# Convolution stage of an attention and mixture-of-experts kernel: another order of the work on TensorE, VectorE and ScalarE, row maxima kept in one column, and the batch loop written out

## What was changed

- TensorE's, VectorE's and ScalarE's lists of the convolution stage are put in another order. On TensorE `max_scores` of unit 0 comes after all of `conv(b, 2, ...)` and no longer after two of its four pieces. On VectorE `even_odd` is called by itself instead of inside `turn`, and the zeroing of `acc` (now `clear`) comes early in the stage.
- `mcol` holds one column for each half of a unit instead of 128 columns of which one was filled. `max_row` loads that column as its weights and writes one partition of PSUM; its memset goes.
- Batches 1 to 7 are written out one after the other on every engine, and all their waits are on constants.
- ScalarE's two first `exps` get a further wait each, on `s_rlo`.

```diff
@@ -34,6 +34,11 @@
 YR = 3
 
 
+def first(b):
+
+    return isinstance(b, int) and b == 0
+
+
 def wait(eng, sem, count):
 
     if isinstance(count, int) and count <= 0:
@@ -158,7 +163,7 @@
         wol = a_sb("wol", [P, 2, 2 * C], f32r)
         acc = a_sb("acc", [P, KC, INNER], f32)
         xg = a_sb("xg", [P, TOK], f32)
-        mcol = a_sb("mcol", [P, 2, 2, P], f32r)
+        mcol = a_sb("mcol", [P, 2, 2], f32r)
         negid = a_sb("negid", [P, P], f32r)
         tmp = a_sb("tmp", [P, 2, INNER], f32)
         eg = tmp[:, :, :].rearrange("p a b -> p (a b)")
@@ -415,7 +420,7 @@
                              rt[:, g % 2, :, :]).then_inc(s_sd[g % 2], 16)
 
             def spilled(b, groups):
-                there = 16 * groups if isinstance(b, int) else sp.snap(b * 64 + 16 * groups)
+                there = b * 64 + 16 * groups
                 sp.wait_ge(s_sd[0], there)
                 sp.wait_ge(s_sd[1], there)
 
...
-                ready = 1 if isinstance(b, int) else sp.snap(b + 1)
-                x_next = x_d[nxt, :, :] if isinstance(b, int) else x_d[sp.snap(nxt), :, :]
+                x_next = x_d[nxt, :, :]
...
-                    store_mid(b - 1, sp.snap(b * 2 - 1))
-                    wait(sp, s_mid, sp.snap(b * 32))
-                    wait(sp, s_rt, sp.snap(b + 0))
-                        wait(sp, s_sc[i], sp.snap(b * 16 * KC))
                 sp.dma_start(xt, x_next).then_inc(s_xt, 16)
-            with sp.Fori(1, B) as b:
+            for b in range(1, B):
...
@@ -547,13 +551,12 @@
                 for at in (0, HALFW + NB):
                     nc.gpsimd.memset(f(t[:, :, at:at + HALFW]), 0.0)
             nc.gpsimd.memset(f(ones_sq[:, :]), 1.0).then_inc(s_const, 1)
-            nc.gpsimd.memset(f(mcol[:, :, :, :]), 0.0).then_inc(s_const, 1)
             nc.gpsimd.memset(f(vh[:, :, INNER:VW]), 1.0).then_inc(s_const, 1)
             nc.gpsimd.memset(tmp[:, :, :], 0.0).then_inc(s_acc, 2)
             nc.gpsimd.memset(f(mask[:, :]), 0.0).then_inc(s_const, 1)
             nc.gpsimd.memset(f(xr[0][:, :, :]), 0.0).then_inc(s_const, 1)
             nc.gpsimd.memset(vt[0][:, 0:P], 1.0).then_inc(s_const, 1)
-            pool.wait_ge(s_const, 11)
+            pool.wait_ge(s_const, 10)
             nc.gpsimd.affine_select(out=vt[0][:, 0:P], in_=vt[0][:, 0:P], compare_op=ALU.is_gt, fill=0.0,
                                     base=0, pattern=[[1, P]], channel_multiplier=-1).then_inc(s_tri, 1)
             nc.gpsimd.iota(code[:, :, :], [[-NTOK, 2], [-P, KC]], base=2 * NTOK, channel_multiplier=-1,
@@ -630,7 +633,7 @@
             def batch(b):
                 for g in range(8):
                     rotate(b, g)
-                if isinstance(b, int):
+                if first(b):
                     with pool.Fori(0, HEADS // 2 - 1) as hp:
                         pair(b * UNITS + hp * 8)
                 else:
...
@@ -868,7 +871,7 @@
             def max_row(n, k):
                 wait(pe, s_red, 2 * n + 2)
                 for p in range(2):
-                    last = mm(MX[:, p * P:(p + 1) * P], mcol[:, k % 2, p, :], negid[:, :], True, True)
+                    last = mm(MX[0:1, p * P:(p + 1) * P], mcol[:, k % 2, p:p + 1], negid[:, :], True, True)
                 last.then_inc(s_mt, 1)
 
             def scores(n, k, p, first=None):
@@ -932,46 +935,49 @@
                         values(n, k, p, range(4, KC))
 
             def batch(b):
-                prev = None if isinstance(b, int) else b - 1
+                prev = None if first(b) else b - 1
                 n = b * UNITS
-                for g in range(4):
-                    conv_q(b, g)
+                conv_q(b, 0)
+                conv_q(b, 1)
                 if prev is not None:
                     out_transpose(prev, 0)
+                conv_q(b, 2)
+                conv_q(b, 3)
                 conv(b, 0, 0)
+                if prev is not None:
+                    out_transpose(prev, 1)
                 conv(b, 0, 1)
                 if prev is not None:
                     out_project(prev, 0)
-                    out_transpose(prev, 1)
                 conv(b, 0, 2)
                 conv(b, 0, 3)
                 conv(b, 1, 0)
                 conv(b, 1, 1)
+                conv(b, 1, 2)
                 if prev is not None:
                     out_project(prev, 1)
-                conv(b, 1, 2)
                 conv(b, 1, 3)
                 conv(b, 2, 0)
                 if prev is not None:
                     route_in(prev)
                 conv(b, 2, 1)
+                conv(b, 2, 2)
+                conv(b, 2, 3)
                 if prev is not None:
                     pe.wait_ge(s_xr, b + 0)
                 max_scores(n, 0, 0, b * 384 + 96)
-                conv(b, 2, 2)
+                conv(b, 3, 0)
                 max_scores(n, 0, 1)
-                conv(b, 2, 3)
+                conv(b, 3, 1)
                 max_row(n, 0)
+                conv(b, 3, 2)
+                scores(n, 0, 0, b)
+                max_scores(n + 1, 1, 0)
+                conv(b, 3, 3)
+                scores(n, 0, 1, b)
+                max_scores(n + 1, 1, 1)
                 if prev is not None:
                     pe.wait_ge(s_lg, b + 0)
-                conv(b, 3, 0)
-                max_scores(n + 1, 1, 0)
-                conv(b, 3, 1)
-                conv(b, 3, 2)
-                scores(n, 0, 0, b)
-                conv(b, 3, 3)
-                max_scores(n + 1, 1, 1)
-                scores(n, 0, 1, b)
 
                 def heads_next(hp):
                     return [None, b * 384 + hp * 96 + 96, b * 384 + hp * 96 + 192]
...
@@ -1009,7 +1015,7 @@
             mm(PV[1][:, 80:80 + EXP], ones_row[:, :], rank_row[:, :], True, True).then_inc(t_col, 1)
             pe.wait_ge(s_wTlo, len(setup))
             batch(0)
-            with pe.Fori(1, B) as b:
+            for b in range(1, B):
                 batch(b)
 
 
...
@@ -1163,7 +1169,7 @@
             def row_copy(n, k):
                 st, q, _ = par_of(k)
                 wait(act, s_mt, n + 1)
-                copy(qst[st][MROW:MROW + 1, q * QT:(q + 1) * QT], MX[MROW:MROW + 1, 0:QT]).then_inc(s_mrow, 1)
+                copy(qst[st][MROW:MROW + 1, q * QT:(q + 1) * QT], MX[0:1, 0:QT]).then_inc(s_mrow, 1)
 
             def exps(n, k, p):
                 wait(act, s_st, 2 * n + p + 1)
@@ -1207,17 +1213,18 @@
                                 row_norm(route, g)
 
             def batch(b):
-                prev = None if isinstance(b, int) else b - 1
-                rot_hi(b, 0)
+                prev = None if first(b) else b - 1
                 if prev is not None:
                     out_hi(prev, 0)
+                middle_copy(b, 0)
+                rot_hi(b, 0)
                 rot_hi(b, 1)
-                rot_hi(b, 2)
-                middle_copy(b, 0)
-                rot_hi(b, 3)
                 if prev is not None:
                     gate_tanh(prev, 0)
+                rot_hi(b, 2)
+                if prev is not None:
                     out_hi(prev, 1)
+                rot_hi(b, 3)
                 middle_copy(b, 1)
                 rot_hi(b, 4)
                 if prev is not None:
@@ -1227,14 +1234,16 @@
                 rot_hi(b, 6)
                 if prev is not None:
                     row_transposed(prev)
-                rot_hi(b, 7)
-                row_copy(b * UNITS, 0)
                 v_hi(b, 0)
                 v_hi(b, 1)
+                rot_hi(b, 7)
                 middle_copy(b, 3)
+                row_copy(b * UNITS, 0)
+                v_hi(b, 2)
+                act.wait_ge(s_rlo, b * 8 + 7)
                 exps(b * UNITS, 0, 0)
-                v_hi(b, 2)
                 v_hi(b, 3)
+                act.wait_ge(s_rlo, b * 8 + 8)
                 exps(b * UNITS, 0, 1)
                 if prev is None:
                     with act.Fori(0, HEADS // 2 - 1) as hp:
...
@@ -1406,7 +1415,6 @@
             def turn(b, g):
 
                 cg, odd = g // 2 - 2, g % 2
-                even_odd(b, cg, odd)
                 dve.wait_ge(s_rlo, b * 8 + g - 1)
                 dve.wait_ge(s_eo, b * 8 + 2 * cg + odd + 1)
                 tt(rot_a[odd], vt[odd][:, :], table(cos_sb, g), ALU.mult)
@@ -1445,7 +1453,7 @@
 
             def take_max(n, k, p):
                 wait(dve, s_mx, 2 * n + p + 1)
-                nc.vector.tensor_reduce(mcol[:, k % 2, p, MROW:MROW + 1], MX[:, :], AX, ALU.max).then_inc(s_red, 1)
+                nc.vector.tensor_reduce(mcol[:, k % 2, p:p + 1], MX[:, :], AX, ALU.max).then_inc(s_red, 1)
 
             def exp_lo(n, k, p):
                 wait(dve, s_ex, 2 * n + p + 1)
@@ -1472,6 +1480,10 @@
                 return v.rearrange("p (o e) -> p o e", o=1).to_broadcast([P, KC, EXP])
 
             all3 = (slice(None),) * 3
+
+            def clear(n):
+                wait(dve, s_tr, n * 4 + 4)
+                nc.vector.memset(acc[:, :, :], 0.0)
 
             def logits(n):
                 wait(dve, s_rt, n + 1)
```

(84 more changed lines are left out.)

## The program it belongs to

```python
x = x + conv_attention(_ln_c(x))               # _ln_c: layer norm over channels
t = to_tokens(x)
t = t + experts(_ln_t(t))                      # 8192 tokens, 8 experts, top 2
out = from_tokens(t)

def conv_attention(x):                         # 8 heads of 32
    inp = x + 2.0 * sinu
    q = conv2d(inp, wq)                        # 1 x 1, 128 -> 256
    k = conv2d(inp, wk, 1, 1)                  # 3 x 3
    v = conv2d(inp, wv, 1, 1)                  # 3 x 3
    q, k, v = split_heads(q), split_heads(k), split_heads(v)
    q = q * cos + rotate_every_two(q) * sin
    k = k * cos + rotate_every_two(k) * sin
    attn = softmax(einsum('bhid,bhjd->bhij', q, k) * SCALE)
    attn = einsum('bhij,hg->bgij', attn, mix)
    out = einsum('bhij,bhjd->bhid', attn, v)
    o = conv2d(out, wo) + bo
    a, g = split(o, 2)
    return a * sigmoid(g)
```

## The kernel as it stood

| | |
|---|---|
| time, median of 3 runs | 3048.92 us (3046.03 to 3050.79) |
| the profiled execution, its own time | 3044.3 us |
| its span in the profile | 3042.6 us, 54782 instructions |
| granted TensorE clock, mean | 0.969 of full speed |
| PE (TensorE matmul) busy | 2841.2 us, 93% |
| PEld (TensorE weight load) busy | 2665.9 us, 88% |
| DVE (VectorE) busy | 2269.0 us, 75% |
| ACT (ScalarE) busy | 1469.0 us, 48% |
| POOL (GpSimd) busy | 1395.8 us, 46% |

### One profiled run, no edit

One profiled execution on the slowest core, in us unless ns is written; L12 is line 12 of the kernel. 1 busy time (PEld: TensorE's weight loads), 2 busy tenths in 40 slices (PEclk: granted clock), 3 DMA queues, 4 the chain that ended last, 5 costly groups with the idle time before them and its releaser, 6 DMA issues.

```text
span 3042.6 us, 54782 instructions
## 1 busy us (share of the span) xinstructions
PE 2841.2 (93%) x20238; PEld 2665.9 (88%) x20238; DVE 2269.0 (75%) x3470; ACT 1469.0 (48%) x1884; POOL 1395.8 (46%) x1056
## 2 busy tenths in 40 slices
PE   6999989998999899999999899989998999958996
PEld 5899889997999899988998899979997999847776
DVE  6677778777877787777877787778777887655663
ACT  2455435543555355534554355535553455435771
POOL 4244524543454434552464245443455246336883
PEclk9999999999999999999999999999999999969998
DMA  2555020102010210102010211020011111137665
GB/s 110 189 195 200 29 73 22 37 18 91 22 38 26 77 36 24 41 31 72 22 45 11 89 32 30 25 91 22 25 39 56 47 32 59 43 115 250 231 223 210
DMA packets 88838, 230.51 MB, mean 76 GB/s; under 512 B 17160, under 2 KB 17746, under 8 KB 88566
## 3 DMA queue, kind: packets, MB, share of 16 engines
q1 hardware_dynamic: 79478, 209.96, 20.5%
q0 software_dynamic: 9088, 16.94, 1.7%
HBM read 90.76 MB, written 96.89 MB: 62 GB/s over the span
## 4 chain that ended last, share of the span: by engine, by line
PE 73%; issue 7%; DVE 7%; POOL 4%; DMA 4%; ACT 3%; SPq 1%; DVEq 0%; POOLq 0%; ACTq 0%
PE PV L708 46%; PE ST L708 14%; PE MX L708 12%; DMA wt<-wall 2%; DVE rt L1417 1%; POOL acc L587 1%; DVE ul L1370 1%; ACT h L1100 1%; DMA qst<-stk 1%; DMA stk<-rt 1%; ACT xr L1100 1%; DVE mcol L1448 1%; POOL rt L580 1%; POOL E L595 1%; POOL E L593 1%
## 5 line engine op out<-in xcount | busy, mean ns | idle before, releaser
L587 POOL TENSOR_TENSOR acc<-acc,tmp 128x256 f32<-128x256 f32 x512 | 802.8, 1568 | 1282.6 <-DVE tmp L1463 1280.3
L708 PE MATMUL PV<-vh,El 128*128 128x258 f32 x4096 | 1189.7, 290 | 27.5 <-DVE vl L1443 22.1
L708 PE MATMUL PV<-vh,Eh 128*128 128x258 f32 x4096 | 1162.1, 284 | 0.0
L708 PE MATMUL PV<-vl,Eh 128*128 128x256 f32 x4096 | 1152.2, 281 | 0.0
L1100 ACT ACTIVATE Eh<-ST 128x1024 fp32r<-128x1024 f32 x512 | 526.2, 1028 | 765.1 <-PE ST L708 765.1
L1448 DVE TENSOR_REDUCE mcol<-MX 128x1 fp32r<-128x1024 f32 x512 | 625.8, 1222 | 313.4 <-PE MX L708 310.6
L708 PEld LDWEIGHTS PV<-vh,El 128*128 128x128 f32 x4096 | 777.6, 190 | 59.4 <-DVE vl L1443 20.5
L708 PEld LDWEIGHTS PV<-vl,Eh 128*128 128x128 f32 x4096 | 783.4, 191 | 25.5 <-issue 3.8
L708 PEld LDWEIGHTS PV<-vh,Eh 128*128 128x128 f32 x4096 | 777.4, 190 | 0.0
L1453 DVE TENSOR_TENSOR El<-E,Eh 128x1024 fp32r<-128x1024 f32 x512 | 635.2, 1241 | 0.0
L1100 ACT ACTIVATE E<-ST 128x1024 f32<-128x1024 f32 x512 | 522.2, 1020 | 0.0
(11 more groups left out here) (245 smaller groups left out, 3476.8 us busy)
## 6 DMA issues: line engine op xcount, KB each, us to landing
rows<-xr SPq DMA_DIRECT2D x68, 520.0 KB, 6.2
stk<-rt SPq DMA_DIRECT2D x64, 512.0 KB, 2.7
kst<-stk SPq DMA_DIRECT2D x192, 128.0 KB
qst<-stk SPq DMA_DIRECT2D x192, 128.0 KB
wt<-wall SPq DMA_DIRECT2D x39, 514.0 KB
wt<-wall SPq DMA_DIRECT2D x39, 512.5 KB
xrow<-rows SPq DMA_DIRECT2D x39, 260.0 KB
wall<-yrows SPq DMA_DIRECT2D x32, 256.0 KB, 4.6
```

The costliest lines, as they stand in the source:

```text
L587: nc.gpsimd.tensor_tensor(acc[:, ic, :], acc[:, ic, :], tmp[:, p, :], ALU.add).then_inc(s_acc, 1)
L708: return nc.tensor.matmul(o, w, m, start=start, stop=stop)
```

## Expected

TensorE was taken to bound the kernel. About 61 us of waits, 15 us of clock and 8 us from one-column max_row sum to 84 us, so 2965 us, 8 times in 10 between 2928 and 3006 us.

## Timing with the edit

The edit saved 3.7% of the run time.

The changed kernel took 2935.1 us (median of 4 runs, 2931.9 to 2938.0), the kernel before 3047.5 us beside it. The ratio is 0.963, with a 95% interval of 0.9616 to 0.9645: 112 us less. The forecast was 2965 us.

A forecast was written before the change was run, and what follows sets the result against it.

The forecast's parts named there:

- four large waits of the convolution stage: TensorE's waits for qst, vl, El and at the loop top, 75.5 us over all batches; about 61 us expected back.
- The wait for qst: Head of the score chain, before unit 0's max_scores: two more convolution pieces ahead of it return all 28.6 us.
- the wait for vl: TensorE's wait for the last low part of v ahead of the first values: about 15 of 22.1 us saved.
- that for El: TensorE's wait for the halves of the output's split: other convolutions fill the gap, saving half, about 8 us.
- The jump at the top of the loop: Wait marked "issue" at the top of the loop over batches: written out there is no jump, saving 9.6 us.
- 15 us of clock: Granted clock after TensorE idles in the convolution stage: about 40 us lost in all, 15 us returned with fewer gaps.
- One column of weights in max_row: In each unit's max_row, loading one column instead of 128 saves 0.03 us, times 256 units, 8 us.
- The written-out waits: In the units, which run at TensorE's pace: waits written out as constants change nothing.
- The early zeroing of acc: Slower case: VectorE held, wait for qst grows 4 us in 7 batches, about 3077 us; chance of slower 0.06.

## Looking back

### Why the prediction was right in its sign and short in its size

The kernel took 2935.1 us where 2965 us were forecast, with a range from 2928 to 3006. The main cause of the 112 us that it gained is the new order of the convolution stage on TensorE, VectorE and ScalarE together. With the order of before put back in the changed kernel it took 3005.9 us instead of 2935.1, so the order is worth 71 us. The rest is the written-out loop, 15 us (2949.8 us with the loop put back), and the maxima in one column, 13 us (2948.4 us with 128 columns put back). These three sum to 99 of the 110 us by which the changed kernel is faster than the kernel before beside these runs (3045.0 us). The parts are not independent, since a pause that is taken away lets TensorE run sooner into the next, and by the intervals of the ratios the two small ones are uncertain by some 7 us each. Of the 71 us, 44 us go with one move (max_scores of unit 0 put early again: 2979.0 us); which moves make the rest, no run parts.

By another account, from the two profiles: TensorE's pauses (span less busy time) fell from 201 to 151 us (51 us), the clock that was withheld (span times the share that was not granted) from 94 to 62 us (about 33, from means given to three places), and a unit from 7.90 to 7.80 us: 0.05 us of it for the columns, in 256 units 13 us, and 0.03 to 0.05 us for the constant waits, in the 224 units of batches 1 to 7 some 7 to 11 us. That is 104 to 108 us of the 109 by which the spans differ.

- **TensorE bounds the kernel, and its four large waits of the convolution stage are what can be gained: right.** The waits for qst, vl and El and the top of the loop summed to 75.5 us, and 75.5 - 14.3 - 4.3 - 1.5 = 55 us were gained of them.
- **The wait for qst comes back whole, 28.6 us: only half of it did.** It went to 14.3 us. TensorE did get two pieces of convolution to do before it needs qst, but it also arrives earlier, for the pauses ahead are shorter, and qst is there at the same moment as before, 42 us after the start of the stage. Undoing this one move cost 44 us, 34 of it wait and 10 clock. But the reason was told too simply: with max_scores, max_row and scores put late in the kernel before, and ScalarE's list left as it was, the time was 3057.5 us, slower by 0.4%, for the wait only moved to the middle sums (1.3 to 26.3 us). There ScalarE stood 7.3 us before the row copy of one batch, with the high parts of v and the middle copy still behind it; in the change these come ahead of the row copy. That this is why the move pays is read from the traces, and not shown by a run of its own.
- **15 us of the wait for vl and 8 us of that for El: right in kind, too low.** 17.8 and 13.7 us were gained. The prediction put the gain for vl in part down to moving max_scores, and the runs speak against that: with max_scores early again the wait stayed at 4.3 us, and with max_scores late in the kernel before at 22.1 us. Which move does it stays open.
- **The jump at the top of the loop, 9.6 us: right.** With the loop put back the row "issue" was there again, with 9.4 us. It is no measure of the whole: a second pause came with it and others shrank, and all pauses together grew by 7.2 us.
- **Nothing new appears: tacitly assumed, and wrong.** The wait for `acc` ahead of the transposes rose from 3.8 to 16.2 us, as they stand two pieces earlier and GpSimd's last addition wasn't done. All in all 51 us of pauses were gained where 61 were forecast.
- **15 us of clock come back: less than half of what did, and the largest miss.** About 33 us did. What was lost had been sized well: 40 us over all batches by the forecast, 37 us in batches 1 to 7 by the clock records of the trace. That only 15 us of it would come back stood there without a working. Of the two or three falls to the lower level (1.2 GHz) in each of those batches, one was left in four batches, and 7 us stayed withheld. The Trainium skill, TensorE: Matmul & The Clock Gate (section Terms), puts the penalty at half of the time that is spent at half clock. That is how the withheld clock is counted here, and the trace agrees: with 33 us for it the account above closes within 5 us.
- **One column of weights in max_row saves 0.03 us per unit, 8 us: too little.** It was 0.05 us and 13 us. The profile has 187 ns for a load of 128 columns of mcol and 82 ns for one of a single column. The Trainium skill, TensorE: Matmul & The Clock Gate (section LDWEIGHTS), states that a load's time goes with its columns, at 1.2 columns per ns. For 127 columns less that makes an estimate of 106 ns, and the trace agrees with 105. Two loads save 210 ns per unit, and 50 ns of that show in the unit's length: about a quarter.
- **The written-out waits change nothing in the units: wrong.** With the loop put back a unit took 7.82 to 7.85 us instead of 7.80. Part of the extra time stands at the first matmuls of scores, which wait for another engine: from the start of the first matmul of scores to that of the second it was 0.15 us with waits from a register and 0.12 us with constants, in two groups of scores per unit.
- **The early zeroing of acc could hold VectorE and delay q and k: it did not.** qst was there 41.6 us after the start of the stage, against 42.4 before.

What stays open is which pauses bring the clock down. It fell less often with shorter pauses, and with max_scores early again, which made the pause for qst about 6 us in each stage, it fell again in the stage of every batch from 1 to 7. But with the sum of pauses unchanged (200.5 and 201.4 us) the clock that was withheld still grew from 94 to 110 us, and the kernel was 13 us slower. In one stage of that kernel it fell 18 us ahead of the longest pause, behind five pauses of 0.9 to 1.5 us. No run here parts the length of a pause from its place.

### What to carry to other kernels

Before an engine's own independent work is moved ahead of a long wait, look at what stands behind the moved instruction on the other engines. Undone in the reordered kernel, the move of max_scores cost 44 us; made in the old one, with the other engines' lists nearly as they were, it cost 13 us. Count the clock apart from the pauses; it was a third of the gain. And where hundreds of equal rounds run at one engine's pace, compare one round in both traces to the hundredth of a microsecond.

### What the runs showed of the hardware

- With waits worked out from a loop's register a unit took 7.82 to 7.85 us, with constants 7.80 us, though TensorE is hardly ever idle in the profile there: 29 units took 235.6 against 234.4 us. At the top of the loop TensorE stood still for about 1.6 us (9.4 us in 6 waits).
- Two matmuls with one column of weights let the next begin after 0.12 us, those with 128 columns after 0.17 us, with 128 moving columns in both.
- Two kernels with equal pauses of TensorE (201.4 and 200.5 us) differed by 16 us in the clock that was withheld. In one the clock fell behind pauses of no more than 1.5 us.
